# A band normalised in two parts of rows, and the last eviction of x1 moved ahead of the correlation's

## The diff under test

The band of image t is cut at row pair 16 of 32. Its first part, for each half of the image, is normalised by ScalarE in step t itself: one piece between the square of the kernel and ScalarE's copies into conv_w, the other behind those copies. The second part stays at the start of step t + 1. The halo copies are split in the same way, and the order of DMA issues and the counts waited for go with them. ScalarE's last eviction of x1 (take_x1(3)) stands ahead of the correlation's two evictions. In the step where no next image follows (ahead is false) no part is taken early. TensorE's instructions keep their order.

```diff
@@ -72,6 +72,9 @@
 
 
 SHIFT_CUT = 112
+
+
+BAND_CUT = 16
 
 
 def columns(table):
@@ -328,16 +331,18 @@
 
 
                 b0, b1 = band[slot]
-                g = PAIRS - 1
-                copies = (
-                    ((b0[64:96, 1:PAIRS], b0[32:64, 0:g]), (b0[96:128, 0:g], b0[0:32, 1:PAIRS]),
-                     (b1[0:32, 0:1], b0[32:64, g:PAIRS])),
-                    ((b1[0:32, 1:PAIRS], b1[96:128, 0:g]), (b1[32:64, 0:g], b1[64:96, 1:PAIRS]),
-                     (b0[96:128, g:PAIRS], b1[64:96, 0:1])),
-                )
-                for h in order:
-                    sp.wait_ge(band_own[h], per(t, 1, 1))
-                    for dst, src in copies[h]:
+                g, m = PAIRS - 1, BAND_CUT
+                copies = {
+                    (0, 0): ((b0[64:96, 1:m + 1], b0[32:64, 0:m]), (b0[96:128, 0:m - 1], b0[0:32, 1:m])),
+                    (0, 1): ((b1[0:32, 1:m + 1], b1[96:128, 0:m]), (b1[32:64, 0:m - 1], b1[64:96, 1:m]),
+                             (b0[96:128, g:PAIRS], b1[64:96, 0:1])),
+                    (1, 0): ((b0[64:96, m + 1:PAIRS], b0[32:64, m:g]), (b0[96:128, m - 1:g], b0[0:32, m:PAIRS]),
+                             (b1[0:32, 0:1], b0[32:64, g:PAIRS])),
+                    (1, 1): ((b1[0:32, m + 1:PAIRS], b1[96:128, m:g]), (b1[32:64, m - 1:g], b1[64:96, m:PAIRS])),
+                }
+                for part, h in order:
+                    sp.wait_ge(band_own[h], per(t, 2, part + 1))
+                    for dst, src in copies[part, h]:
                         sp.dma_start(dst, src).then_inc(band_halo, 16)
 
             def q_halos(t):
@@ -379,25 +384,29 @@
             def step(t, slot, conv=True, kern=True, first=True, ahead=True):
                 k, c = t - 1, t - 2
                 if kern and first:
-                    halos(k, 1 - slot, (0, 1))
+                    halos(k, 1 - slot, ((1, 0), (1, 1)))
                 elif kern:
-                    sp.wait_ge(band_own[0], per(k, 1, 1))
+                    sp.wait_ge(band_own[0], per(k, 2, 1))
                     sp.dma_start(band[1 - slot][0][96:128, 0:PAIRS - 1], band[1 - slot][0][0:32, 1:PAIRS]
                                  ).then_inc(band_halo, 16)
                 if conv:
                     store(c, 0)
+                    store(c, 1)
                 if kern:
                     q_halos(k)
                 if kern and first:
                     shift_k(k)
-                if conv:
-                    store(c, 1)
                 if t + 2 < B:
                     sp.wait_ge(apply_bank, per(t, CHUNKS, CHUNKS))
                     load(t + 2, slot)
                 if conv:
                     store(c, 2)
+                if ahead:
+                    halos(t, slot, ((0, 0),))
+                if conv:
                     store(c, 3)
+                if ahead:
+                    halos(t, slot, ((0, 1),))
                 if not (first or kern):
                     for s in range(3):
                         for n in range(STORES):
@@ -411,11 +420,11 @@
             def await_band(b):
 
                 if b < B - 1:
-                    pe.wait_ge(band_halo, per(b, 96, 96))
+                    pe.wait_ge(band_halo, per(b, 160, 160))
                 else:
-                    pe.wait_ge(band_halo, per(b, 96, 16))
+                    pe.wait_ge(band_halo, per(b, 160, 16))
                     for h in range(HALVES):
-                        pe.wait_ge(band_own[h], per(b, 1, 1))
+                        pe.wait_ge(band_own[h], per(b, 2, 1))
                         pe.wait_ge(band_copied[h], 1)
 
             def move_k(j, bank):
@@ -1023,15 +1032,17 @@
                 act.wait_ge(setup_zero, SETUP_ZEROS)
                 A.activation(warm[:], half_power[:], ACT.Exp)
 
-            def normalise_band(b, slot, halves):
+            def normalise_band(b, slot, pieces):
 
                 act.wait_ge(x1_out, per(b, CHUNKS, CHUNKS))
                 act.wait_ge(y_neg, per(b, 1, 1))
-                if b >= 2:
-                    act.wait_ge(conv_bank, per(b - 2, CHUNKS, CHUNKS))
-                for h in halves:
+                for part, h in pieces:
+                    g0, g1, read = ((0, BAND_CUT, BAND_CUT // PPC + 1), (BAND_CUT, PAIRS, CHUNKS),
+                                    (0, PAIRS, CHUNKS))[part]
+                    if b >= 2:
+                        act.wait_ge(conv_bank, per(b - 2, CHUNKS, read))
                     own_rows = slice(64 * h, 64 * h + 64)
-                    A.activation(band[slot][h][own_rows, :, 1:1 + W], x1[b % 3][own_rows], ACT.Identity,
+                    A.activation(band[slot][h][own_rows, g0:g1, 1:1 + W], x1[b % 3][own_rows, g0:g1], ACT.Identity,
                                  bias=neg_mr[own_rows], scale=rstd[1][own_rows]).then_inc(band_own[h], 1)
 
             def square_kernel(b):
@@ -1086,7 +1097,7 @@
             def step(t, slot, conv=True, kern=True, first=True, ahead=True):
                 k, c = t - 1, t - 2
                 if kern:
-                    normalise_band(k, 1 - slot, (0, 1) if first else (0,))
+                    normalise_band(k, 1 - slot, ((1, 0), (1, 1)) if first else ((2, 0),))
                 if kern and not first:
                     for dst, rows in ((band[1 - slot][0][64:96, 1:PAIRS, 1:1 + W], x1[k % 3][32:64, 0:PAIRS - 1]),
                                       (band[1 - slot][1][0:32, 0:1, 1:1 + W], x1[k % 3][32:64, PAIRS - 1:PAIRS])):
@@ -1120,16 +1131,21 @@
                 take_x1(0)
                 take_x1(1)
                 take_x1(2)
+                take_x1(3)
                 if kern:
                     act.wait_ge(qk_scaled, per(k, 1, 1))
                     act.wait_ge(corr_done, per(k, 1, 1))
                     A.activation(corr_sb[:], ps_corr, ACT.Copy, scale=qk_scale[:]).then_inc(corr_out, 1)
                     A.activation(corr_last_sb[:], ps_corr_last, ACT.Copy, scale=qk_scale[:]
                                  ).then_inc(corr_out, 1)
-                take_x1(3)
                 if kern:
                     square_kernel(k)
+                if ahead:
+                    normalise_band(t, slot, ((0, 0),))
+                if kern:
                     spread_kernel(k, 1 - slot)
+                if ahead:
+                    normalise_band(t, slot, ((0, 1),))
 
             run_steps(setup, step)
```

## What the kernel has to compute

```python
def _L0_conv_ref(x, w_phi, w_theta, w_g, w_mask):
    phi1 = softmax(_conv1x1(x, w_phi).reshape(b, -1), axis=1).reshape(b, c, n)
    g1 = softmax(_conv1x1(x, w_g).reshape(b, -1), axis=1).reshape(b, c, n)
    theta = _conv1x1(x, w_theta).reshape(b, c, n)
    att = einsum('bcn,bdn->bcd', g1, phi1)
    y = einsum('bcd,bdn->bcn', att, theta)
    return einsum('bihw,oi->bohw', y.reshape(b, ic, h, w), w_mask)

def _L1_conv_ref(x, w_qk, weight, temperature):
    q, k = split(conv(x, w_qk, (3, 3), 'VALID'), 2, axis=1)   # strided
    q, k = l2_normalize_per_sample(q), l2_normalize_per_sample(k)
    attn = correlation of q (padded by 2) with k, 5 x 5 shifts, C x C
    ak = conv(attn, weight, 'VALID')                           # 3 x 3 taps
    ak = ak / max(norm(ak, per output channel), EPS)
    kern = weight[None] + ak * temperature                     # one per image
    return relu(conv(x, kern, padding 1))

x = x + _L0_conv_ref(_gn(x), ...)      # x is (8, 32, 128, 128) float32
x = x + _L1_conv_ref(_gn(x), ...)
```

## The kernel as it stood

| | before |
|---|---|
| time, median of 3 runs | 498.46 us (497.98 to 501.07) |
| the profiled execution | 496.74 us, span 494.9 us |
| TensorE (PE) busy | 449.1 us, 91% of the span |
| VectorE (DVE) busy | 294.3 us, 59% |
| ScalarE (ACT) busy | 205.3 us, 41% |
| mean granted TensorE clock | 0.966 of full speed |
| granted clock, 260.1 to 262.0 us | 0.50 |
| granted clock, 313.5 to 316.0 us | 1.00 |
| chain that ended last | PE 76%, DVE 13%, ACT 7%, issue 2% |

### Its profile

How to read it: one execution, slowest core, us unless ns; L and a number is a source line. 1 busy time by engine, 2 the same in 40 slices (tenths; PEclk the granted TensorE clock), 3 DMA queues, 4 the chain that set the end, 5 groups by cost and what they waited for, 6 DMA issues and landing times.

```text
span 494.9 us, 8369 instructions
## 1 busy us (share of the span) xinstructions
PE 449.1 (91%) x3388; PEld 188.1 (38%) x3388; DVE 294.3 (59%) x713; ACT 205.3 (41%) x403; POOL 25.1 (5%) x37
## 2 busy tenths in 40 slices
PE   5896998999988999799989999899889997789995
PEld 2352343624352334334352335243533443235431
DVE  6788774389347946686638844892578045823321
ACT  1043745364445625472527443644356153512100
POOL 1000001000010001000100010000100000000000
PEclk9999997999998999999998999999989998879998
DMA  8902932656187806791497329760529050502154
GB/s 238 197 0 60 216 67 76 127 107 151 39 191 166 192 4 170 171 201 45 111 221 170 87 64 210 163 152 27 137 57 199 3 153 7 119 9 44 44 110 102
DMA packets 51858, 56.98 MB, mean 115 GB/s; under 512 B 5686, under 2 KB 42444, under 8 KB 50892
## 3 DMA queue, kind: packets, MB, share of 16 engines
q1 hardware_dynamic: 51820, 56.45, 50.7%
HBM read 17.95 MB, written 16.78 MB: 70 GB/s over the span
## 4 chain that ended last, share of the span: by engine, by line
PE 76%; DVE 13%; ACT 7%; issue 2%; POOL 1%; ACTq 0%; POOLq 0%
PE conv_ps L438 33%; PE wide L504 12%; PE mats L524 6%; PE conv_ps L625 5%; ACT x L1117 4%; PE wide L557 4%; PE wide L490 3%; DVE bn L905 3%; PE mats L541 3%; PE wide L514 2%; PE mats L530 2%; DVE band L870 2%; PE conv_ps L453 2%; DVE kern_sb L808 1%; DVE conv_w L817 1%
## 5 line engine op out<-in xcount | busy, mean ns | idle before, releaser
L438 PE MATMUL conv_ps<-band,conv_w 128*64 128x512 f32 x768 | 187.8, 622 | 2.3 <-DVE conv_w L817 1.1
L438 PEld LDWEIGHTS conv_ps<-band,conv_w 128*64 128x64 f32 x768 | 50.6, 140 | 99.7 <-issue 82.9
L750 DVE SCALAR_TENSOR_TENSOR x<-conv_ps,x 128x512 f32<-128x512 f32 x64 | 43.7, 683 | 45.4 <-PE conv_ps L438 45.0
L905 DVE BATCH_NORM_STATS2 bn<-x 128x6 f32<-128x512 f32 x64 | 40.2, 682 | 50.5 <-ACT x L1117 50.3
L504 PE MATMUL wide<-band,weight_sb 128*64 128x462 f32 (+1 forms) x192 | 61.0, 780 | 3.8 <-DVE band L870 3.8
L1101 ACT ACTIVATE raw<-raw,neg_max 128x512 f32<-128x512 f32 x64 | 45.5, 711 | 43.9 <-DVE neg_max L939 38.6
L1034 ACT ACTIVATE band<-x,neg_mr,rstd 64x4096 f32<-64x4096 f32 x15 | 57.1, 3805 | 8.2 <-DVE neg_mr L1011 5.5
L1117 ACT ACTIVATE x<-wide,mean_x 128x512 f32<-128x512 f32 x64 | 39.7, 688 | 26.1 <-PE wide L557 25.2
L857 DVE TENSOR_SCALAR_CACHE_REDUCE raw<-wide 128x512 f32<-128x512 f32 x64 | 40.3, 686 | 6.5 <-PE wide L490 6.4
L1056 ACT COPY qk<-wide 128x168 f32<-128x168 f32 (+1 forms) x48 | 10.5, 291 | 77.6 <-PE wide L504 77.6
L776 DVE BATCH_NORM_STATS2 bn<-xin 128x6 f32<-128x512 f32 x64 | 39.6, 676 | 2.6 <-DMA xin<-x 2.6
(11 more groups left out here) (103 smaller groups left out, 361.9 us busy)
## 6 DMA issues: line engine op xcount, KB each, us to landing
out<-x SPq DMA_DIRECT2D x128, 128.0 KB, 2.5
band<-band SPq DMA_DIRECT2D x29, 503.8 KB, 6.2
xin<-x SPq DMA_DIRECT2D x28, 512.0 KB, 9.1
kT<-kT SPq DMA_DIRECT2D x14, 196.0 KB
kT<-kT_ends SPq DMA_DIRECT2D x14, 196.0 KB
xin<-x SPq DMA_DIRECT2D x8, 192.0 KB, 4.2
weight_sb<-weights SPq DMA_DIRECT2D x1, 816.5 KB, 8.3
xin<-x SPq DMA_DIRECT2D x4, 128.0 KB, 5.0
```

The source lines that it names most:

```text
L438: mm = nc.tensor.matmul(conv_ps[64 * h:64 * h + 64, c % CONV_BANKS, :], conv_w[slot][:, h, kw, :], band[slot][h][:, PPC * c:PPC * (c + 1), ...
L750: V.scalar_tensor_tensor(y, conv_ps[:, c % CONV_BANKS, :].rearrange("p (g w) -> p g w", w=W), 0.0, y, ALU.max, ALU.add).then_inc(y_out, 1)
L905: ins = V.bn_stats(bn[1][:, n, :], x1[t % 3][:, PPC * n:PPC * (n + 1), :])
```

## On the chip

The kernel now needs 3.2% more time.

| | before | after |
|---|---|---|
| median | 498.22 us | 514.41 us (513.46 to 515.32) |
| ratio of the times | | 1.0324, 95% interval 1.0261 to 1.0388 |
| profiled span | 494.9 us | 511.7 us |
| TensorE's wait for ScalarE's copies into conv_w | none | 20.2 us, in six places |

The change makes the kernel 3.2% slower.

The account below looks back on a forecast made before the run. TensorE was taken to bound the span, waiting at step ends for other engines' small work. The sum 5 x 1.8 + 0.5 + 2 x 1.6 - 1 = +11.7 us gave 510.5 us, 506 to 516 eight times in ten.

Parts of the forecast that it names:

- the clock: At the 12 matmuls starting each step: longer TensorE idle invites the lower clock, two more slow starts, 1.6 us each.
- the last full step: The step without a following image, where no band part is taken early: it only gains, 1 us.
- The late conv_w: At step ends: ScalarE's copies complete conv_w 2.15 us later; about 1.8 us per step after the logits absorb part.
- The first of the six step ends: First step end with the added wait: VectorE's gain is nearer 2 us there, so the net loss is 0.5 us.
- The move of the eviction: Before the correlation's evictions: frees VectorE earlier, so the chain to conv_w starts about 1.0 us earlier per step.
- The early band brings nothing: After the step boundary: shorter band work gains nothing, as ScalarE waited for the maximum and halos landed long before.
- the two costs: At step starts and the first step end: two more low-clock starts at 1.6 us each, and 0.5 us net.
- The way to the other side: At ScalarE's wait for the placed kernel: the piece hides there, 1.0 us gained seven times, 491.5 us; over 1% faster 0.03.

## Review

### Why the prediction was right, and which terms were too small

The change as a whole was forecast to take the kernel from 498.5 to 510.5 us, in a range of 506 to 516. It took 514.4 us, 1.0324 of the time before (1.0261 to 1.0388). The direction and the mechanism were right; two terms of the sum were mis-sized, the clock above all. (The terms forecast add up to 11.7 us, which makes 510.2 and not 510.5.)

The main cause is the order of ScalarE's instructions at the end of a step. The first early band piece stands ahead of ScalarE's four copies into conv_w, the placed kernel that TensorE's next convolution needs, and it waits for neg_mr, which VectorE makes only behind its own copies. In the trace after, ScalarE idles 4.68 us, works 2.10 us on the piece and then copies for 0.90; TensorE waits up to 3.37 us, 20.2 us in six steps, for copies that it never waited for before. With the copies put ahead of the early pieces, and all else of the change kept, the kernel took 484.9 us, 0.976 of the time before: against 1.032, the order alone is worth some 28 us.

Five full steps, from TensorE's first convolution matmul of one to that of the fifth after it, read in the chain of each profile, split the loss. Each term is the difference to the row above:

| kernel | five steps, us | term, us |
|---|---|---|
| before | 262.83 (103.02 to 365.85) | |
| x1's last eviction moved, nothing else | 255.69 (102.20 to 357.89) | the move: -7.1 |
| the whole change, copies first | 255.71 (103.68 to 359.39) | the split itself: 0.0 |
| the whole change, wait filled with matmuls | 269.72 (106.24 to 375.96) | the wait: +14.0 |
| the whole change | 280.47 (104.54 to 385.01) | the clock: +10.8 |

The move's 7.1 us have two parts. In the three of the five steps that started at full clock before, it gained 1.02 to 1.13 us each, which makes 5.3 in five. The other 1.8 came in the two steps that had started slow and no longer did (they gained 1.84 and 2.09). The kernel before had thus lost 1.8 us to the clock already, and of the 10.8 us against full clock the change added 9.0.

The whole profiled execution, before and after, with what had been forecast for each stretch:

| stretch | before | after | difference | forecast |
|---|---|---|---|---|
| up to the matmul of the kernel's norm in the first of the six steps with the wait | 98.19 | 97.34 | -0.9 | 0 |
| from there to the first convolution matmul | 4.83 | 7.20 | +2.4 | +0.5 |
| the five full steps | 262.83 | 280.47 | +17.6 | +12.2 |
| the last full step | 53.18 | 51.88 | -1.3 | -1.0 |
| the rest | 75.87 | 74.81 | -1.1 | 0 |
| all | 494.9 | 511.7 | +16.8 | +11.7 |

Term by term:

- **The late conv_w.** Forecast: complete 2.15 us later than before, 1.0 us of gain by the eviction's move already taken off, and about 1.8 once the wait of the second half of the logits had absorbed a part, 9.0 in the five steps. Measured: from the matmul of the kernel's norm to the first convolution matmul 7.19 us (320.96 to 328.15) where it had been 4.92 (308.61 to 313.53), 2.27 later; in the five steps 14.0 of wait less 5.3 of the move, 8.7 in all and 1.7 a step. This step held. The piece was estimated at 1.95 us, half of the whole; it took 2.10.
- **The clock.** This term failed by size. It was to add 3.2 us, from two more step starts at the low clock. It added 9.0 us in five steps, and not one of the six starts escaped: the 12 matmuls took 4.41 to 5.39 us where three of the six had taken 2.80. In the two stretches of 5.38 us the granted clock was 0.50, the lower of the two levels (1.2 of 2.4 GHz); in one of 4.49 us it was 0.62 on average. Two of the six starts were thus worse than the worst among them before (4.49). The estimate also let the logits absorb a part in every step. At full clock they do absorb 0.6 us of a late conv_w (their second half took 1.69 us before, and 1.07 with the wait filled). Behind a slow start of the kernel before they took 1.07 already (from 264.62), so nothing was left to absorb there, and behind 5.39 us of matmuls, with the clock still low, they took 1.33. The cause is shown, not argued: three useless matmuls in the wait, with the first convolution matmul again 7.19 us behind that of the norm (314.82 to 322.01), held the granted clock at 1.00, the 12 matmuls at 2.80 us, and the kernel at 501.1 us in place of 514.4. The Trainium skill's page "TensorE: Matmul & The Clock Gate", section "What's actually happening", says that the throttled state is the default and that activity releases it. The traces agree: behind the idle wait the clock was 0.50 to 0.63, behind the filled one 1.00.
- **The first of the six step ends** was to cost 0.5 us, as VectorE's gain there was taken as nearer 2. This term was too small as well. The norm was used 0.98 us earlier (TensorE's idle for it fell from 1.23 to 0.25), no more than in the other steps, and the stretch up to the convolution grew by 2.4.
- **The move of the eviction.** It was to bring 1.0 us a step, and brought 1.02 to 1.13. VectorE was free when the norm came (5.62 us idle before it, where it had been 1.08 us late). What was not forecast is the clock that comes back with it: alone the move took the kernel to 484.3 us, 0.9751 of before (0.9701 to 0.98), 11.3 us below 495.6. That the shorter waits of TensorE are what kept the clock up fits the trace; no run tests it by itself. With the move left out of the whole change the kernel took 521.0 us in one run, so the move helped there too, under the larger loss.
- **The last full step, where nothing is taken early,** was to gain 1 us. It took 51.88 us where it had taken 53.18: 1.3 us, about as forecast.
- **The early band brings nothing.** It was forecast so, because ScalarE waited for the maximum behind it anyway. With the split band and without it, and no late copies, the five steps agree within 0.02 us and the whole within 0.6 us (484.9 and 484.3). Up to the first of these steps the two profiles differ by 1.5 us (103.68 and 102.20); between 50 and 70 us, ahead of any late copy, the granted clock was 0.91 in one and 1.00 in the other.

So the two costs were 7.7 us too small, the gains 2.2 too small, and the wait 0.3 too large. That they partly cancel is luck, and it is why 514.4 lies inside the range. The split into terms is read from one profiled execution of each kernel.

The way to the other side that was named was 491.5 us, with the piece hidden while ScalarE waits for the placed kernel. It did not occur, as neg_mr came 1.1 us after the copies could have started (324.83 against 323.76).

### What to carry to other kernels

ScalarE took its instructions in their order here: the placed kernel was there at 323.76, where VectorE's copies of it start, and ScalarE's copies stood behind the band piece until 327.19. The Trainium skill's page "PSUM — Partial Sum Buffer", section "Engine vs sequencer instructions", states that ScalarE's queue is strict FIFO; by that rule, the trace agrees. So a piece of work put into an engine's idle time delays all that stands behind it by the wait for that piece's own inputs: compare when the inputs are there with when the next urgent instruction is due, and put the urgent one first.

A wait added to TensorE in front of a dense stretch has a second price, the clock behind it: here 2.2 us a step against full clock, beside 2.8 of waiting. Price both, and test the second by filling the wait. And when a change has two parts, run each alone: here the eviction's move alone was a gain of 2.5%, and the loss that the early band piece makes hid it.

### What the runs showed of the hardware that was not expected

The slow stretch behind an idle is not of one size. In the kernels before, after and with the filled wait the same 12 matmuls took 2.80, some 4.2 to 4.5, or 5.39 us, with the granted clock at 1.00, 0.62 to 0.65 on average, and 0.50. All twelve and a part of the logits behind them can fall into the low clock (0.50 from 328.1 to 334.0 us in the kernel after, the logits 1.33 us in place of 1.07).

The clock did not need the long wait to fall. In the kernel before, TensorE's longest idle ahead of the slow start at 260.18 was 1.32 us, with small matmuls and half of the logits behind it. The granted clock was still 1.00 from 257 to 260 us, and 0.50 from 260.1 us on.

Work that nobody needs can pay: with 3 us of useless matmuls in each wait the kernel ran in 0.978 of the time without them (1.0101 over 1.0324, both against the kernel before).
